# Layer 0 of batches 6 and 7 as fp32 matmuls of words, with new orders of the first three pairs

## The chip, the cores and the metric

The kernel runs on one core of a Trainium2 chip. The metric is the device time of one execution in microseconds (us), as the median of several runs. The engines are TensorE (PE in the profile, with its weight loads as PEld), VectorE (DVE), ScalarE (ACT), GpSimd (POOL) and SyncE (SP). SP and POOL issue the DMAs here and compute next to nothing.

## The reference

There are 32 batches. x of a batch has 128 rows and 2048 columns, in fp32.

```
# layer 0: each batch picks one of 16 matrices of 128x128
W = weights[condition]
x = x + einsum('bct,bcd->bdt', x, W)
# layer 1: a linear layer 2048 -> 2048 and gated low-rank experts
base = einsum('btd,od->bto', x, W)
logits = einsum('btd,ed->bte', x, Wr) + bias     # 8 experts
gates = softmax over the 2 best experts
h = einsum('btd,erd->bter', x, A)                # rank 16 for each expert
x = x + base + 2.0 * einsum('bter,bte,eor->bto', h, gates, B)
```

Layer 0's product and the added x become one product, since the kernel adds the identity to each 128x128 matrix. The same is done for W of layer 1.

## The kernel before

**Layer 1.** Two batches form a pair, so there are 16 pairs. The activations of a pair are a 2x2 block matrix (A11, A12, A21, A22: a batch by half of the inner dimension), and the weights of half of the outputs are another. They are multiplied by seven block products, M1, M2, M6, M5, M7, M4 and M3 in that order for all pairs but the last, over sums of blocks (S1 to S4 of the activations, T1 to T4 of the weights). Each operand is held as two fp16 parts, high and low, so that one product step k is three fp16 matmuls of 128x512, and a product has eight steps k = 0 to 7. M1 and M2 of the very first pair are plain fp32 matmuls instead. The first half of the outputs is computed for all pairs (about the first 832 us, f = 0), the second half after it (f = 1) from parts that were spilled to DRAM.

**Layer 0** turns x of a batch into blocks. `layer0(b, gs)` issues group g of batch b: four 128x128 tiles of the transposed product into one of three PSUM banks, `raw[n % 3]` with n = 4b + g. For the batches below `PLAIN` (6) a tile is one fp32 matmul of x as loaded with the matrix. For the others x and the matrix are first split into fp16 parts by `split_x` (four ACTIVATEs of ACT at L849, four scalar_tensor_tensors of DVE at L1273 and some small work), and a tile is three fp16 matmuls. A group may start when the bank it takes has been read (`bank_freed`).

**Scales.** The parts need scales by powers of two that come from bounds of the data. For each batch ACT sums |x| (`bound_x`, L835), DVE takes the maximum (`top_x`, L1219), PE turns it across the partitions (`turn_x`, L712 and L713), DVE joins it (`join_x`, L1225), PE spreads it (`spread_x`, L717) and DVE takes it in (`scale_x`, L1233). The reads of the raw banks into `full` (`split_a1`, `split_a2`: L897, L915) need the result of both batches of a pair.

**Gates.** `route(b)` is 48 matmuls of batch b (L606), `gates(b)` 12 small instructions of DVE (first L1393) and one of ACT (`exponentials`, L956), `turn_gated(b)` a transpose of PE (L702), `split_gated(b)` a copy of ACT (L964) and a subtraction of DVE (L1418). The three kinds of PE transposes share one bank, ps_g, and wait for each other's readers.

**Weights.** In the first pair the weights of layer 1 are split in 28 `pieces` of 1024 elements a partition: ACT writes the high part (L1021) and DVE the low one (L1448); ACT may be two pieces ahead of DVE. The first pair's products wait for the pieces that they read. M1 and M2 of the second pair read the last eight. From then on POOL loads the other half of the weights for its bounds (`next_bound`, L1033).

**Order.** Every engine has its own queue, written out by hand for the first three pairs (0, 1, 2), with numbers that say between which steps k of a product something stands; from pair 3 (`LATER`) a loop has a fixed pattern. An engine waits for semaphores in the order of its queue, and what stands behind a waiting instruction waits too. SP's queue holds all loads of x (`load_half`, L332) and of layer-0 matrices (`load_matrix`, L313), the spills (L338, L344) and the stores. `load_matrix(b)` waits until the batch b - 2, which has the same buffer, is through layer 0 (for b from PLAIN + 2 on until the split of the matrix is done); `load_half(b, 0)` waits, for 2 < b < PLAIN + 2, for the bound of batch b - 1, which uses the place as scratch.

## Time and profile before

| | |
|---|---|
| median of 3 runs | 1524.8 us (1523.8 to 1525.24) |
| profiled execution, its own time | 1525.77 us |
| span of the profiled execution | 1524.0 us |
| PE busy in the span | 1469.4 us, 96% |
| DVE busy | 677.9 us, 44% |
| ACT busy | 557.2 us, 37% |
| POOL busy | 106.4 us, 7% |
| mean granted clock | 0.988 |

The span goes from the first to the last instruction; the 1.77 us between it and the run's own time lie around it. The shares are means over stages with different limits, so each stage has to be read by itself. A granted clock of 1.00 is TensorE's full 2.4 GHz, 0.50 is 1.2 GHz.

### The profile page before, as it was taken

To read this page: it belongs to the slowest core of one execution; us is meant where nothing else is said; L and a number is where in the kernel's file an instruction comes from. 1 tells how busy PE (TensorE), PEld (TensorE's weight loads), DVE (VectorE), ACT (ScalarE), POOL (GpSimd) and SP (SyncE) were. 2 spreads that over 40 slices of the span, in tenths; PEclk is the share of its full clock that TensorE was granted. 3 is DMA by queue.
4 is the path that set the end of the run, shared out by engine and by line. 5 is a ranking of instruction groups with operands and counts; after the bars stand their busy time and mean duration, and the time that the engine had idled before them with its cause. 6 is when DMAs were issued, how large, how long until landed. Compare 5 with 4: busy or idle time off the path is not lost.

```text
span 1524.0 us, 22616 instructions
## 1 busy us (share of the span) xinstructions
PE 1469.4 (96%) x8856; PEld 766.4 (50%) x8856; DVE 677.9 (44%) x1548; ACT 557.2 (37%) x1007; POOL 106.4 (7%) x161
## 2 busy tenths in 40 slices
PE   3788999999999999999999999999999999999999
PEld 2445655656555555555555544444444444444444
DVE  5996567776876786778776410000000000000000
ACT  5776666465655565565555210000000000000000
POOL 0000001111111111121110000000000000000000
PEclk8898999999999999999999999999999999999999
DMA  9227556455544554564552493444344444434430
GB/s 331 92 71 254 196 198 244 155 174 188 201 159 141 203 188 151 177 197 162 172 189 111 146 348 128 128 128 124 120 126 128 128 128 128 122 122 126 128 125 28
DMA packets 89546, 242.47 MB, mean 159 GB/s; under 512 B 10306, under 2 KB 18242, under 8 KB 89186
## 3 DMA queue, kind: packets, MB, share of 16 engines
q1 hardware_dynamic: 79282, 209.50, 40.9%
q0 software_dynamic: 10160, 31.53, 7.1%
q8 instruction: 71, 1.16, 0.3%
q14 instruction: 33, 0.27, 0.1%
HBM read 135.74 MB, written 105.25 MB: 158 GB/s over the span
## 4 chain that ended last, share of the span: by engine, by line
PE 53%; DVE 1%; ACT 0%; DMA 0%; issue 0%; ACTq 0%; DVEq 0%
PE bank_x L676 16%; PE bank_z L676 14%; PE raw L676 11%; PE bank_y L676 6%; PE ps_ra L606 1%; PE bank_x L624 1%; PE raw L588 1%; PE bank_z L624 1%; PE bank_y L624 1%; PE raw L624 1%; DMA w_spill<-wall 0%; DVE x_ring L1273 0%; ACT wall L1045 0%; DVE comb L1357 0%; DVE wall L1475 0%
## 5 line engine op out<-in xcount | busy, mean ns | idle before, releaser
L676 PE MATMUL bank_x<-wall,comb 128*128 128x512 f16 x2280 | 512.2, 379 | 0.0
L676 PEld LDWEIGHTS bank_x<-wall,comb 128*128 128x128 f16 x2280 | 220.6, 98 | 257.4 <-issue 0.2
L676 PE MATMUL bank_z<-wall,comb 128*128 128x512 f16 x1536 | 344.7, 380 | 0.0
L676 PEld LDWEIGHTS bank_z<-wall,comb 128*128 128x128 f16 x1536 | 150.3, 98 | 178.5 <-issue 1.9
L1434 DVE SCALAR_TENSOR_TENSOR out_sb<-bank_z,back,out_sb 128x512 f32<-128x512 f32 x32 | 23.9, 748 | 426.7 <-PE bank_z L624 426.7
L676 PE MATMUL raw<-wall,comb 128*128 128x512 f16 x768 | 171.0, 379 | 0.0
L676 PE MATMUL bank_y<-wall,comb 128*128 128x512 f16 x744 | 170.1, 381 | 0.0
L676 PEld LDWEIGHTS raw<-wall,comb 128*128 128x128 f16 x768 | 75.1, 98 | 90.6
L676 PEld LDWEIGHTS bank_y<-wall,comb 128*128 128x128 f16 x744 | 70.8, 98 | 82.2 <-issue 1.0
L542 POOL DMA_DIRECT2D w_spill<-wall x112 | 75.8, 679 | 508.0 <-DVE wall L1475 501.8
L606 PE MATMUL ps_ra<-ra_parts,comb 128*128 128x136 f16 x1536 | 99.8, 227 | 6.4 <-DVE ra_parts L1519 6.0
L606 PEld LDWEIGHTS ps_ra<-ra_parts,comb 128*128 128x128 f16 x1536 | 95.8, 100 | 9.8 <-DVE ra_parts L1519 6.1
L849 ACT ACTIVATE x_ring<-x_ring,x_scale 128x512 f16<-128x512 f32 x104 | 71.8, 714 | 67.5 <-DVE x_ring L1273 67.5
L1003 ACT ACTIVATE full<-bank_x,back 128x512 f32<-128x512 f32 x9 | 6.2, 687 | 200.6 <-PE bank_x L624 200.6
L588 PE MATMUL raw<-wc_parts,x_ring 128*128 128x128 f16 x1248 | 75.6, 219 | 4.0 <-ACT full L897 3.7
L1273 DVE SCALAR_TENSOR_TENSOR x_ring<-x_ring,x_scale 128x512 f16<-128x512 f32 x104 | 75.6, 747 | 7.0 <-ACT x_ring L849 3.7
L588 PEld LDWEIGHTS raw<-wc_parts,x_ring 128*128 128x128 f16 x1248 | 71.7, 98 | 8.6 <-issue 4.7
L835 ACT ACTIVATE x_ring<-x_ring 128x512 bf16<-128x512 f32 x120 | 73.7, 619 | 3.8 <-DMA x_ring<-x 3.8
L1003 ACT ACTIVATE full<-raw,back 128x512 f32<-128x512 f32 x8 | 5.5, 687 | 181.0 <-PE raw L624 181.0
L956 ACT ACTIVATE rt<-rt 128x8 f32<-128x8 f32 x32 | 6.6, 208 | 156.5 <-DVE rt L1399 156.5
L1428 DVE SCALAR_TENSOR_TENSOR out_sb<-bank_y,back,out_sb 128x512 f32<-128x512 f32 x32 | 23.9, 748 | 86.3 <-PE bank_y L624 86.3
L1475 DVE SCALAR_TENSOR_TENSOR wall<-wall,w_scale 128x256 f16<-128x256 f32 x96 | 45.8, 479 | 25.4 <-ACT wall L1045 24.3
(171 smaller groups left out, 1315.4 us busy)
## 6 DMA issues: line engine op xcount, KB each, us to landing
x_spill<-comb SPq DMA_DIRECT2D x105, 512.0 KB, 4.0
comb<-x_spill SPq DMA_DIRECT2D x105, 512.0 KB, 3.4
x_ring<-x SPq DMA_DIRECT2D x64, 512.0 KB, 5.6
out<-out_sb SPq DMA_DIRECT2D x111, 256.0 KB, 4.3
w_spill<-wall POOLq DMA_DIRECT2D x112, 128.0 KB, 2.6
wall<-w_spill SPq DMA_DIRECT2D x7, 2048.0 KB, 10.1
wall<-wT SPq DMA_DIRECT2D x8, 1024.0 KB, 10.8
wall<-wT POOLq DMA_DIRECT2D x8, 1024.0 KB, 7.1
```

The lines of the kernel that those rows point to most:

```text
L542: pool.dma_start(w_spill[NEXT_BLOCKS[what], k].rearrange("p (h n) -> p h n", h=2) [:, :, half * HN:(half + 1) * HN], ring[:, n % 2]).then_ ...
L588: mm = nc.tensor.matmul(raw[n % 3][:, i * P:(i + 1) * P], x_part(b, g, left)[:, i * P:(i + 1) * P], wc_parts[:, b % 2, right, :], start=(l ...
L606: mm = nc.tensor.matmul(ps_ra[:, 0:RA], left, ra_parts[:, k, right, :], start=(k == 0 and part + right == 0), stop=(k == K - 1 and part == 1))
L624: mm = nc.tensor.matmul(into, stationary[:, side, left, :], parts[:, c, right, :], start=False, stop=(left == 1), skip_group_check=True)
L676: mm = nc.tensor.matmul(into[:], left, tile[:, right * NQ:(right + 1) * NQ], start=(opens and k == 0 and part + right == 0), stop=(k == KH ...
L835: nc.scalar.activation(idle, x_words(b, i), ACT.Abs, accum_out=x_sums[:, i:i + 1]).then_inc(x_sums_in, 1)
L849: nc.scalar.activation(x_part(b, i, 0), x_words(b, i), ACT.Copy, scale=x_scale[:, 0:1]).then_inc(x_high_in, 1)
L1003: nc.scalar.activation(into, source_x(f, q)[:], ACT.Copy, scale=scale_back(f, q)).then_inc(c21_in, 1)
L1273: nc.vector.scalar_tensor_tensor(x_part(b, i, 1), x_words(b, i), x_scale[:, 0:1], x_part(b, i, 0), ALU.mult, ALU.subtract).then_inc(x_low_ ...
L1428: nc.vector.scalar_tensor_tensor(slot11, bank_y[:], scale_back(f, q), slot11, ALU.mult, ALU.add).then_inc(c11_in, 1)
L1434: nc.vector.scalar_tensor_tensor(slot12, bank_z[:], scale_back(f, q), slot12, ALU.mult, ALU.add).then_inc(c12_in, 1)
L1475: nc.vector.scalar_tensor_tensor(ring[:, n % 2, 1, :], source_of(n), w_scale[:, W1:W1 + 1], ring[:, n % 2, 0, :], ALU.mult, ALU.subtract). ...
```

## The change

`PLAIN` goes from 6 to 8. Batches 6 and 7 no longer have `split_x`; their layer 0 is 16 fp32 matmuls each instead of 48 fp16 ones. The waits of the loads that are bound to PLAIN move with it: `load_matrix` of 8 and 9 now waits for layer 0 of batch 6 and 7, `load_half` of 8 and 9 for the bounds of 7 and 8, and the first `split_x`, that of batch 8, waits for all of layer 0 of batch 7. The hand-written orders of pairs 0 to 2 change on SP, PE, ACT and DVE. What they issue stays the same but for the splits.

```diff
-PLAIN = 6
+PLAIN = 8
...
@@ SP, pair 0 and 1
-            spill(0, S2)
             load_matrix(3)
-            store22(0, 0)
             load_matrix(4)
             spill(0, A12)
             store11(0, 0)
             spill(0, S1)
+            spill(0, S3)
             spill(0, A22)
+            spill(0, S2)
             load_half(4, 0)
-            spill(0, S3)
+            store22(0, 0)
+            load_half(4, 1)
+            store21(0, 0)
+            spill(1, A11)
             spill_gated(0)
-            load_half(4, 1)
-            spill(1, A11)
-            store21(0, 0)
-            spill(0, S4)
+            store12(0, 0)
             load_half(5, 0)
...
             load_half(7, 0)
             load_matrix(7)
+            spill(1, S4)
             load_half(7, 1)
-            spill(1, S4)
-            load_matrix(8)
+            spill_gated(1)
             spill(1, S1)
-            spill_gated(1)
@@ PE
-            product(0, 0, M1, {5: lambda: (layer0(1, (2,)), layer0(1, (3,)))})
-            product(0, 0, M2, {2: lambda: turn_gated(0, 2, 3), 4: lambda: route(1)})
-            product(0, 0, M6, {4: lambda: turn_gated(1, 2, 3)})
+            product(0, 0, M1, {1: lambda: layer0(1, (2,)), 4: lambda: turn_gated(0, 2, 3), 5: lambda: layer0(1, (3,))})
+            product(0, 0, M2, {4: lambda: route(1)})
+            product(0, 0, M6, {7: lambda: turn_gated(1, 2, 3)})
...
-            layer0(2, (3,))
-            product(0, 0, M3, {5: lambda: layer0(3, (0,))})
+            product(0, 0, M3, {4: lambda: layer0(2, (3,)), 5: lambda: layer0(3, (0,))})
...
-            product(0, 1, M2, {1: lambda: route(3), 3: lambda: turn_x(4, 3, 3), 5: lambda: (spread_x(4), turn_gated(3, 5, 3))})
+            product(0, 1, M2, {1: lambda: turn_gated(2, 4, 3), 2: lambda: route(3), 4: lambda: turn_x(4, 3, 3), 5: lambda: (spread_x(4), turn_gated(3, 5, 3))})
...
-            product(0, 2, M1, {5: lambda: layer0(6, (0,))})
-            route(5)
+            product(0, 2, M1, {2: lambda: turn_gated(4, 7, 3), 7: lambda: route(5)})
@@ ACT, pair 2
             split_s3(2)
-            split_x(6)
             next_bound(5)
+            split_gated(4)
             split_a22(2)
             bound_x(7)
             split_s1(2)
-            split_gated(4)
@@ DVE, pair 0
             split_s2(0)
-            pieces(4, 1)
+            pieces(4, 2)
             gates(1)
             make_s4(0)
             low_s1(0)
-            pieces(5, 2)
+            pieces(6, 1)
             split_gated(1)
             pieces(7, 2)
             top_x(2)
...
             join_x(3)
-            pieces(13, 1)
             finish22(0, 0)
-            pieces(14, 1)
+            pieces(13, 2)
             scale_x(3)
```

In PE's queue, from the end of M2 of pair 0 (L668, bank_y) over M6 (bank_x) into M5 (bank_z), stood before:

```order
L668 MATMUL bank_y<-wall,comb 128x512 x4
L624 MATMUL bank_y<-b_parts,gated_parts 128x512 x3
L676 MATMUL bank_x<-wall,comb 128x512 x12
L702 MATMUL ps_g<-ident,gated 128x128
L676 MATMUL bank_x<-wall,comb 128x512 x12
L676 MATMUL bank_z<-wall,comb 128x512 x12
L712 MATMUL ps_g<-ident,x_top 1x128
```

and now:

```order
L668 MATMUL bank_y<-wall,comb 128x512 x4
L624 MATMUL bank_y<-b_parts,gated_parts 128x512 x3
L676 MATMUL bank_x<-wall,comb 128x512 x21
L702 MATMUL ps_g<-ident,gated 128x128
L676 MATMUL bank_x<-wall,comb 128x512 x3
L676 MATMUL bank_z<-wall,comb 128x512 x12
L712 MATMUL ps_g<-ident,x_top 1x128
```

The transpose of batch 1's gated rows (L702) stands three steps k later in M6; `turn_x` of batch 2 (L712) stands where it stood.

In DVE's queue, in pair 1, from the end of `make_s2` (L1359) to the start of the gates of batch 3 (L1393), stood before (L1434 is `finish12` of pair 0, L1375 `low_s1`):

```order
L1357 SCALAR_TENSOR_TENSOR comb<-raw,evac,comb 128x4x128
L1359 SCALAR_TENSOR_TENSOR full<-raw,evac,full 128x512
L1434 SCALAR_TENSOR_TENSOR out_sb<-bank_z,back,out_sb 128x512
L1375 TENSOR_TENSOR comb<-full,comb 128x8x128
L1393 TENSOR_SCALAR rt<-expert_no,lang_f 128x8
```

and now, with line numbers five lower:

```order
L1352 SCALAR_TENSOR_TENSOR comb<-raw,evac,comb 128x4x128
L1354 SCALAR_TENSOR_TENSOR full<-raw,evac,full 128x512
L1370 TENSOR_TENSOR comb<-full,comb 128x8x128
L1429 SCALAR_TENSOR_TENSOR out_sb<-bank_z,back,out_sb 128x512
L1413 TENSOR_TENSOR gated_parts<-ps_g,gated_parts 128x128
L1388 TENSOR_SCALAR rt<-expert_no,lang_f 128x8
```

The subtraction of batch 2's gated rows (L1413, before L1418) now stands ahead of the gates of batch 3; it stood behind them.

In ACT's queue, in pair 2, from `finish21` of pair 1 (L1003) to `next_bound(6)`, stood before:

```order
L1003 ACTIVATE out_sb<-bank_x,back 128x512
L924 ACTIVATE comb<-full 128x8x128
L849 ACTIVATE x_ring<-x_ring,x_scale 128x512 x4
L1033 ACTIVATE wall,w_sums<-wall 128x2048
L931 ACTIVATE comb<-raw,evac 128x4x128 x2
L835 ACTIVATE x_ring,x_sums<-x_ring 128x512 x4
L840 ACTIVATE wc_size<-wc_in 128x128
L939 ACTIVATE comb<-full 128x8x128
L964 ACTIVATE gated_parts<-ps_g 128x128
```

and now, with line numbers three lower:

```order
L1000 ACTIVATE out_sb<-bank_x,back 128x512
L921 ACTIVATE comb<-full 128x8x128
L1030 ACTIVATE wall,w_sums<-wall 128x2048
L961 ACTIVATE gated_parts<-ps_g 128x128
L928 ACTIVATE comb<-raw,evac 128x4x128 x2
L832 ACTIVATE x_ring,x_sums<-x_ring 128x512 x4
L837 ACTIVATE wc_size<-wc_in 128x128
L936 ACTIVATE comb<-full 128x8x128
```

The split of batch 6 (L849) is gone, and the copy of batch 4's gated rows (L961, before L964) stands ahead of `split_a22` (L928) and `bound_x(7)` (L832) instead of behind them.

## Rows read from the trace of the kernel before

**Rows 1.** The page: busy time of the engines over the span.

```profile
PE 1469.4 (96%) x8856; PEld 766.4 (50%) x8856; DVE 677.9 (44%) x1548; ACT 557.2 (37%) x1007; POOL 106.4 (7%) x161
```

**Rows 2.** Busy time by stretch: start:end, length, engines, granted clock, DMA share, GB/s.

```profile
100.00:150.00 50.00, 41.18 (x267) 25.66 (x265) 37.15 (x66) 36.60 (x55) 3.04 (x4) 0.90 0.69 231
150.00:200.00 50.00, 49.95 (x357) 30.49 (x356) 29.33 (x81) 32.03 (x54) 2.99 (x4) 1.00 0.55 189
```

**Rows 3.** PE's timeline, 161 to 189 us: start, duration, what, [idle before it].

```profile
161.29 1.05 PE L584 MATMUL raw<-wc_in,x_ring 128*128 128x128 f32 x8
162.18 2.10 PE L676 MATMUL bank_x<-wall,comb 128*128 128x512 f16 x9
...
187.60 0.83 PE L588 MATMUL raw<-wc_parts,x_ring 128*128 128x128 f16 x12
188.27 2.11 PE L676 MATMUL bank_x<-wall,comb 128*128 128x512 f16 x9
```

**Rows 4.** The page's groups: busy and mean ns | idle before; split of x.

```profile
L849 ACT ACTIVATE x_ring<-x_ring,x_scale 128x512 f16<-128x512 f32 x104 | 71.8, 714 | 67.5 <-DVE x_ring L1273 67.5
L1273 DVE SCALAR_TENSOR_TENSOR x_ring<-x_ring,x_scale 128x512 f16<-128x512 f32 x104 | 75.6, 747 | 7.0 <-ACT x_ring L849 3.7
```

**Rows 5.** PE's timeline, 84 to 118 us.

```profile
84.24 0.27 PE L712 MATMUL ps_g<-ident,x_top 128*1 128x128 f32 x1 [1.81 <-DVE x_top L1219]
...
84.59 3.80 PE L676 MATMUL bank_z<-wall,comb 128*128 128x512 f16 x9
...
94.51 0.27 PE L712 MATMUL ps_g<-ident,x_top 128*1 128x128 f32 x1
...
117.27 2.04 PE L584 MATMUL raw<-wc_in,x_ring 128*128 128x128 f32 x8 [5.51 <-ACT full L897]
```

**Rows 6.** Busy time by stretch, 86 to 88 us (columns as in Rows 2).

```profile
86.00:88.00 2.00, 2.00 (x6) 0.60 (x4) 1.99 (x4) 2.00 (x5) 0.00 (x0) 0.50 0.00 0
```

**Rows 7.** ACT's timeline, 77 to 79 us.

```profile
77.29 0.28 ACT L964 ACTIVATE gated_parts<-ps_g 128x128 f16<-128x128 f32 x1 [1.59 <-PE ps_g L702]
77.46 1.14 ACT L1021 ACTIVATE wall<-wall,w_scale 128x1024 f16<-128x1024 f32 x1
```

**Rows 8.** DVE's timeline, 79 to 118 us.

```profile
79.05 2.47 DVE L1448 SCALAR_TENSOR_TENSOR wall<-wall,w_scale 128x1024 f16<-128x1024 f32 x2
...
94.97 0.41 DVE L1225 TENSOR_REDUCE x_more<-ps_g 1x2 f32<-1x256 f32 x1 [2.62 <-PE ps_g L713]
...
96.87 0.73 DVE L1441 SCALAR_TENSOR_TENSOR out_sb<-bank_x,back,out_sb 128x512 f32<-128x512 f32 x1
...
103.51 13.81 DVE L1448 SCALAR_TENSOR_TENSOR wall<-wall,w_scale 128x1024 f16<-128x1024 f32 x11 [0.53 <-ACT wall L1021]
```

**Rows 9.** PE's timeline, 138 to 145 us: M2 of pair 1.

```profile
138.56 0.27 PE L712 MATMUL ps_g<-ident,x_top 128*1 128x128 f32 x1 [2.42 <-DVE gated_parts L1418]
...
141.85 0.45 PE L702 MATMUL ps_g<-ident,gated 128*128 128x128 f32 x1 [0.46 <-DVE x_pow L1233]
142.09 2.42 PE L676 MATMUL bank_y<-wall,comb 128*128 128x512 f16 x9
```

**Rows 10.** DVE's timeline, 134 to 142 us.

```profile
134.42 1.22 DVE L1375 TENSOR_TENSOR comb<-full,comb 128x1024 f16<-128x1024 f32 x1
135.55 0.23 DVE L1393 TENSOR_SCALAR rt<-expert_no,lang_f 128x8 f32<-128x8 f32 x1
...
138.13 0.28 DVE L1418 TENSOR_TENSOR gated_parts<-ps_g,gated_parts 128x128 f16<-128x128 f32 x1
139.01 0.41 DVE L1225 TENSOR_REDUCE x_more<-ps_g 1x2 f32<-1x256 f32 x1 [0.60 <-PE ps_g L713]
```

**Rows 11.** SP's timeline (issues), 72 to 106 us.

```profile
72.69 0.33 SPq L338 DMA_DIRECT2D x_spill<-comb  x1
...
105.78 0.35 SPq L313 DMA_DIRECT2D wc_in<-w  x1
```

**Rows 12.** ACT's timeline, 190 to 192 us: the copy of batch 4's gated rows.

```profile
191.64 0.28 ACT L964 ACTIVATE gated_parts<-ps_g 128x128 f16<-128x128 f32 x1 [0.39 <-DMA g_spill<-gated_parts]
```

More of the change, by code:

```diff
@@ L423, in _ @@
             spill(1, S2)
+            spill(0, S4)
             spill(1, A12)
             load_half(6, 0)
+            store11(0, 1)
             spill(1, S3)
-            store11(0, 1)
+            load_matrix(6)
             load_half(6, 1)
-            load_matrix(6)
             store21(0, 1)
@@ L432, in _ @@
             load_matrix(7)
+            spill(1, S4)
             load_half(7, 1)
-            spill(1, S4)
-            load_matrix(8)
+            spill_gated(1)
             spill(1, S1)
-            spill_gated(1)
             load_half(8, 0)
             spill(2, A11)
+            spill(2, S2)
             spill(2, A12)
-            spill(2, S2)
             store22(0, 1)
             spill(2, A22)
+            spill(2, S3)
+            load_matrix(8)
             spill(2, S1)
@@ L770, in _ @@
             layer0(5, (1,))
-            product(0, 1, M4, {2: lambda: (route(4), turn_x(6, 4, 3)), 6: lambda: (layer0(5, (2,)), spread_x(6))})
+            product(0, 1, M4, {2: lambda: (route(4), turn_x(6, 4, 3)), 6: lambda: layer0(5, (2,))})
+            spread_x(6)
             layer0(5, (3,))
-            turn_gated(4, 7, 3)
             product(0, 1, M3)
-            product(0, 2, M1, {5: lambda: layer0(6, (0,))})
-            route(5)
-            product(0, 2, M2, {1: lambda: (turn_x(7, 5, 3), layer0(6, (1,))), 2: lambda: spread_x(7), 7: lambda: layer0(6, (2,))})
+            product(0, 2, M1, {2: lambda: turn_gated(4, 7, 3), 7: lambda: route(5)})
+            product(0, 2, M2, {1: lambda: (turn_x(7, 5, 3), layer0(6, (0,)), layer0(6, (1,))), 2: lambda: spread_x(7), 7: lambda: layer0(6, (2,))})
             product(0, 2, M6, {3: lambda: layer0(6, (3,)), 4: lambda: turn_gated(5, 8, 3)})
@@ L781, in _ @@
             route(6)
-            layer0(7, (0,))
+            layer0(7, range(0, 2))
             spread_x(8)
-            layer0(7, range(1, 3))
-            product(0, 2, M4, {2: lambda: layer0(7, (3,)), 3: lambda: turn_w(3, 9, 6)})
-            product(0, 2, M3, {2: lambda: spread_w(3)})
+            product(0, 2, M4, {2: lambda: (layer0(7, (2,)), layer0(7, (3,))), 3: lambda: turn_w(3, 9, 6)})
+            product(0, 2, M3)
+            spread_w(3)
             for p in range(LATER, NP - 1):
@@ L1060, in _ @@
             bound(7, 7, 2)
[L1061 removed]
             split_a2(0)
[L1063 removed]
+            scale_a1(0, A11)
             pieces(0, 1)
+            scale_a1(0, A12)
+            pieces(1, 1)
             exponentials(0)
[L1066 to L1067 removed]
             split_s3(0)
@@ L1085, in _ @@
             bound_x(3)
-            pieces(12, 2)
+            pieces(12, 1)
             snap5(0, 0)
-            pieces(14, 3)
+            pieces(13, 4)
             split_a1(1, (A11,))
@@ L1143, in _ @@
             finish21(0, 2)
+            bound_x(9)
             split_s1(3)
-            bound_x(9)
             for p in range(LATER, NP - 1):
@@ L1666, in _ @@
             join_x(2)
-            pieces(10, 1)
+            pieces(10, 2)
+            scale_x(2)
+            plain_x(2)
             finish11(0, 0)
-            plain_x(2)
-            pieces(11, 1)
-            scale_x(2)
             top_x(3)
@@ L1690, in _ @@
             make_s2(1)
+            low_s1(1)
             finish12(0, 0)
-            low_s1(1)
+            split_gated(2)
             gates(3)
-            split_gated(2)
             join_x(4)
             scale_x(4)
+            plain_x(4)
             split_gated(3)
             split_s2(1)
-            plain_x(4)
             make_s4(1)
@@ L1730, in _ @@
             low_s1(2)
-            split_x(7)
+            split_gated(5)
+            plain_x(7)
             finish11(0, 2)
-            split_gated(5)
+            top_x(8)
             low_a1(3, A12)
-            top_x(8)
             finish22(0, 2)
```

49 lines of the change are left out of this document (21 added, 28 removed).

## The prediction

> **What bounds the kernel now.** I read the page first: PE is busy for 96% of the span and no other engine for half of it [rows 1]. Then the table by stretch: from 150 us on PE is busy for 49.95 of 50 us at a granted clock of 1.00, while DVE and ACT have some 20 us of slack in each 50 [rows 2]. There every added microsecond of PE is a microsecond of the kernel, and work taken from DVE or ACT gives nothing by itself. Before 150 us it is otherwise: between 100 and 150 us PE is busy for only 41.18 us and the mean clock is 0.90 [rows 2]. So I read PE's timeline there for its holes. Three matter: 1.81 us before `turn_x(2)`, which waits for DVE's `top_x(2)`, 5.51 us at 117.27, where group 1 of batch 3 needs a bank that ACT reads late [rows 5], and 2.42 us at 138.56, where `turn_x(4)` waits for DVE's `split_gated(2)` [rows 9]. A hole costs more than itself: after the first one nine matmuls take 3.80 us [rows 5], against 2.11 us elsewhere [rows 3], and the clock granted at 86 to 88 us is 0.50, the level of 1.2 GHz [rows 6]; after the third, nine take 2.42 us [rows 9]. Behind the first two holes stands DVE, which from 79 to 117 us is all but continuously in the weight pieces; its longest wait there is 2.62 us for `turn_x(3)`, and its last eleven pieces take 13.81 us in a row [rows 8].
>
> **Part 1, fp32 instead of three fp16 matmuls, batches 6 and 7.** From start to start a group of fp32 takes 162.18 - 161.29 = 0.89 us and a group of fp16 188.27 - 187.60 = 0.67 us, both at full clock [rows 3]. Two batches have eight groups: 8 x 0.22 = **+1.8 us** on PE, all of it after 187 us, where PE has no hole to hide it. The busy times of the records would say the opposite (8 records of fp32 at a mean of 0.275 us against 12 at 0.219), but records of pipelined matmuls overlap, so starts decide. The Trainium skill (FP8 and Floating Point Precision, TensorE Precision Notes) says that a true fp32 product makes four passes through the array. By that 16 x 4 passes stand against 48, a third more PE time, and the rows agree with it (0.89 / 0.67 = 1.33). What the splits cost ACT and DVE goes: 8 x 0.714 = 5.7 us and 8 x 0.747 = 6.0 us [rows 4]. That lies beside a PE that is never idle there, so it is worth 0; PE stays next.
>
> The moved waits. The split of batch 8 now waits for the end of batch 7's layer 0. By PE's new order that makes it 1 to 2 us later, and what stands behind it on ACT and DVE (the sums of pair 3) with it; PE reads those only after M1 of pair 3, more than 4 us later, so I price it at 0, at most 1. `load_half(9, 0)` waits for `bound_x(8)`, but it waited for PE's group 1 of batch 7 even later than that: 0.
>
> **Part 2, up to 118 us.** Ahead of M1 things are exchanged among engines that then wait for the same loads; I find M1's start unchanged, to 0.3 us. In the first pair `turn_gated(1)` goes from step 4 of M6 to step 7. Three steps are nine matmuls, 2.11 us as a record [rows 3] less 0.16 us of overlap, 1.95 us. ACT's `split_gated(1)`, which waited for it already, began at 77.29 with piece 6 right behind it [rows 7], so both come 1.95 us later, and piece 6's high part ends at 80.5. DVE now has pieces 4 and 5 ahead of `gates(1)`, and comes to piece 6 at 79.8: it waits 0.7 us. It gains 0.5 us, since the gates no longer wait for ACT's exponentials; ACT's next pieces are late by 0.2. So `top_x(2)` is 0.4 to 0.5 us late, and so are PE's hole and all behind it. Next, `finish22(0, 0)` stood one piece behind `join_x(3)`, at 96.87 [rows 8], and M7 had then ended; now it stands right behind the join and finds M7 unfinished: 0.5 us more. DVE's eleven last pieces start at about 104.5 instead of 103.51 [rows 8], and the hole of 117.27 ends about **1.0 us later**. Both ends: -2.3 (DVE's 2.62 us wait for PE nearly goes, if PE runs M5 and M7 earlier and warm) to +1.5.
>
> **Part 3, 118 to 145 us.** In pair 1 `split_gated(2)` now stands ahead of `gates(3)` on DVE, and `low_s1` ahead of `finish12`. The gates take from 135.55 to 138.13 [rows 10]; without them the gated rows are ready at about 135.9 (on the old clock of events) and `turn_x(4)` doesn't wait: PE comes to it at 136.1, as before. But `spread_x(4)` stands one step later and needs `join_x(4)`, which is behind the gates, from 138.4 on; it takes 0.8 us, so PE waits from 137.1 to 139.2, and until 139.7 for `scale_x(4)`. The wait is not gone but stands one step later, with one step more done. The last three steps of M2 start at 139.85 instead of 142.09 [rows 9]: -2.2 us. The clock takes part of it back. Before, these nine matmuls took 2.42 us [rows 9], since six others had already run slowly; now they come right behind the hole. If they run as those after the first hole, they take 3.8 us [rows 5], 1.4 more: **-0.9 us** net (bounds -2.2, if the clock stays up, and 0).
>
> **Sum.** +1.0 - 0.9 + 1.8 = +1.9 us. The profiled execution took 1525.77 us, span and 1.77 us around it; that gives 1527.7. It lies 0.97 us above the median of the runs shown, so against the median the forecast is 1524.8 + 1.9 = **1526.7 us**.
>
> **Rivals.** (a) *The holes shrink and the clock stays up.* For it: the slow stretch after the first hole cost 3.80 - 1.95 = 1.85 us for a hole of 1.81 us [rows 5], and one trace doesn't settle how the clock answers a hole of about that length; a warm M5 brings `turn_x(3)` forward, and with it DVE's pieces by up to 2.3 us. Against it: by my walk that hole gets longer, not shorter. With the lower end of part 2, and -0.9 to -2.2 in part 3: 1.8 - 2.3 - 0.9 = -1.4, 1523.4 us, down to 1522.1.
>
> (b) *ACT blocks behind the copy of batch 4's gated rows.* It is slower than before. `split_gated(4)` has been put ahead of `split_a22(2)` and `bound_x(7)` on ACT. It needs the bank of the previous pair's gated rows to be spilled, and in the trace that spill landed only at 191.6 us, with ACT waiting 0.39 us for it [rows 12]. At that landing `split_a22` would start at 191.9, after it DVE's low part, which route(5)'s second half reads: PE would stand still for some 4 us from 190.4 on and then run slowly for 1.85 us as after the first hole: +5.9 over the forecast, 1532.6 us. Against it: SP's new order issues this spill some 2 us sooner and with one 512 KB transfer fewer ahead; I expect it at 187 to 188. It decides from about 188.5 on.
>
> (c) *SP's queue behind `load_matrix(4)`.* That load waits for the last group of batch 2, and now stands behind `load_matrix(3)` and ahead of the spill of S2, which was issued at 72.69, 33 us before the matrix at 105.78 [rows 11]. The group itself moves from behind M4 into M3, step 4, so the load comes at 108.8. A burst of 4 MB then goes out at once. ACT needs S2's place at 120.9 and x of batch 4 at 122. At the stretch's mean of 231 GB/s [rows 2] 4 MB take 17 us; that mean has pauses in it, so I expect less, about 12. With 17, ACT's `bound_x(4)` and the exponentials behind it are 3 to 4 us late and `gates(2)` with them: +2.5, 1529.2 us.
>
> **How the numbers follow.** Forecast 0.45 (1525.2 to 1528.0), (a) 0.33 (1521 to 1525), (b) 0.07, (c) 0.15. A measurement of this kernel can tell about 0.2% from no change, 3.05 us: faster means under 1521.75, slower over 1527.85. (a) reaches below that only with every bound at its lower end, or with a gain that my walk misses; half of it for that: faster 0.17. Slower: (b), most of (c) and 0.05 of the forecast: 0.24. Same: 0.59. The range leaves out the lowest tenth, under 1521.3, and (b) with the end of (c), over 1530.0.
>
> **What would show it.** In the profile of the changed kernel: groups of batches 6 and 7 as fp32 records 0.89 us apart; no PE hole between 150 and 260 us (a hole near 190 is (b)); the hole at 117 us ending at 118 to 118.5; no wait of PE for L1418's successor before `turn_x(4)`, but 2.1 us before `spread_x(4)` and a clock of 0.50 after it; ACT waiting for x or for S2's spill near 121 us if (c) holds. PE's total busy time should rise by 1 to 3 us. What would make it wrong: another start of M1 than 52.7 us, or a first hole under 1 us.

## The result and the profile after

The changed kernel takes 1530.85 us as a median of 7 runs (1528.51 to 1532.73); the kernel before, run beside it, 1525.24 us (1522.89 to 1527.74). The ratio is 1.0033, with an interval of 1.0023 to 1.0043: 5.6 us more. The forecast was 1.9 us more, and its range ended at 1530.0. The profiled execution has a span of 1529.1 us, against 1524.0.

The page of the kernel after, busy time of the engines [rows 1 before]:

```profile
PE 1471.4 (96%) x8824; PEld 769.0 (50%) x8824; DVE 671.1 (44%) x1534; ACT 552.2 (36%) x999; POOL 106.4 (7%) x161
```

PE is busy for 2.0 us more, inside the forecast 1 to 3 us, but that is partly luck: a slow clock lengthens busy time too, and in the second pair of traces (after_again, before_again, below) the difference is 1473.1 against 1468.4, 4.7 us. DVE and ACT lose 6.8 and 5.0 us. The other 3.1 us of the span are idle time.

Busy time by stretch in the kernel after (start:end, length, the engines, granted clock, DMA share, GB/s), for [rows 2] and [rows 6]:

```profile
100.00:150.00 50.00, 40.25 (x261) 24.94 (x260) 35.81 (x63) 35.21 (x53) 3.04 (x4) 0.90 0.70 244
150.00:200.00 50.00, 49.01 (x331) 29.81 (x330) 25.90 (x73) 28.34 (x49) 2.99 (x4) 1.00 0.52 177
86.00:88.00 2.00, 2.00 (x12) 0.80 (x10) 2.00 (x2) 2.00 (x6) 0.00 (x0) 1.00 0.00 0
```

The row of 150 to 200 us is the news. Before, PE was idle for 0.05 us of it; now it is idle for 0.99.

PE's timeline in the kernel after, its gaps up to 145 us and what follows them [rows 5, 9]:

```profile
79.61 2.76 PE L676 MATMUL bank_z<-wall,comb 128*128 128x512 f16 x12 [0.60 <-DVE comb L1370]
...
83.97 0.27 PE L712 MATMUL ps_g<-ident,x_top 128*1 128x128 f32 x1 [1.59 <-DVE x_top L1214]
...
84.32 2.12 PE L676 MATMUL bank_z<-wall,comb 128*128 128x512 f16 x9
...
92.55 0.27 PE L712 MATMUL ps_g<-ident,x_top 128*1 128x128 f32 x1
...
115.89 2.04 PE L584 MATMUL raw<-wc_in,x_ring 128*128 128x128 f32 x8 [5.93 <-ACT full L894]
...
136.08 0.27 PE L712 MATMUL ps_g<-ident,x_top 128*1 128x128 f32 x1 [1.04 <-DVE gated_parts L1413]
...
139.25 0.17 PE L717 MATMUL ps_g<-x_most,down_row 1*128 1x2 bf16 x1 [2.00 <-DVE x_most L1222]
139.88 0.30 PE L702 MATMUL ps_g<-ident,gated 128*128 128x128 f32 x1 [0.45 <-DVE x_pow L1228]
140.01 3.24 PE L676 MATMUL bank_y<-wall,comb 128*128 128x512 f16 x9
143.05 1.40 PE L624 MATMUL bank_y<-b_parts,gated_parts 128*128 128x512 f16 x3
```

The nine matmuls behind the gap at 84 us take 2.12 us here and 3.80 before: the clock stayed at 1.00. The wait of 2.00 us before `spread_x(4)` is the forecast one, and so are the slow matmuls after it. But `turn_x(4)` still waits 1.04 us. Ahead of the gap at 84 us a second one has come, 0.60 us for DVE's `low_s1` (L1370), with no cost by itself: `turn_x(2)` waits for `top_x(2)` in any case.

PE's timeline in the kernel after, from 190 to 216 us, where the kernel before has no gap:

```profile
190.97 1.59 PE L606 MATMUL ps_ra<-ra_parts,comb 128*128 128x136 f16 x24 [0.77 <-DVE comb L1352]
...
200.03 1.05 PE L584 MATMUL raw<-wc_in,x_ring 128*128 128x128 f32 x8
200.92 0.81 PE L676 MATMUL bank_y<-wall,comb 128*128 128x512 f16 x3
...
209.11 5.35 PE L676 MATMUL bank_z<-wall,comb 128*128 128x512 f16 x24 [0.55 <-DVE comb L1370]
```

The pair L584/L676 is a group of fp32: 200.92 - 200.03 = 0.89 us, as in [rows 3]. A gap costs 0.17 us more than its row says, since the records of matmuls in a row overlap by about that much. The releaser of the gaps is DVE, and DVE waits for ACT. ACT's timeline in the kernel after shows what ACT waits for [rows 12]:

```profile
187.88 0.28 ACT L961 ACTIVATE gated_parts<-ps_g 128x128 f16<-128x128 f32 x1 [5.89 <-DMA g_spill<-gated_parts]
...
204.47 1.06 ACT L898 ACTIVATE comb<-full 128x1024 f16<-128x1024 f32 x1 [3.57 <-DMA x_spill<-comb]
...
213.80 0.69 ACT L984 ACTIVATE out_sb<-bank_x,back 128x512 f32<-128x512 f32 x1 [3.21 <-DMA out<-out_sb]
```

The first is rival (b): the spill landed at about 187.85, where it was expected (187 to 188), and ACT stood still for it. The second is a spill of A11 that SP issued behind a half of x of batch 8. The third is a store that SP issued behind the spill of S1, whose low part DVE made late after that; but x1 and x7 wait for this store as long (3.99 and 4.42 us) without a gap of PE.

**How to compare.** Over a whole trace the shifts mix the change with the clock. So I take PE's `turn_x` instructions as milestones, which stand in every trace (each is one execution), and count from the start of M1. Stretch A goes from M1 to `turn_x(3)`, B to `turn_x(5)`, C to `turn_x(9)`, D to `turn_x(31)`. All in us, each worked out from the start times of PE's timeline:

```
kernel                              A       B       C       D
before                            41.80   59.15   90.29  570.21
before_again                      40.00   58.51   90.48  572.22
x1 old orders, fp32               39.78   59.74   92.30  571.98
x5 old pairs 0-1, new pair 2      42.15   59.47   94.24  570.35
x4 new pairs 0-1, old pair 2      42.44   60.25   90.29  570.24
after                             39.96   60.40   94.65  571.66
after_again                       39.97   60.42   94.17  572.26
x2 new orders, fp16               40.01   61.11   95.42  571.80
x3 after, gated copy back         39.97   61.13   95.12  571.75
x6 after, spill first             42.56   60.39   93.31  570.28
x7 after, both                    40.44   61.29   92.30  571.65
x11 after, split_gated(2) first   42.31   57.75   97.96  571.66
x8 early                          39.53   49.13  108.63  570.60
x9 bounds later                   41.85   49.12   93.48  570.83
x10 two gaps                      39.51   49.12   91.34  570.62
```

A is 39.5 to 40.4 or 41.8 to 42.6 and D is 570.2 to 570.8 or 571.6 to 572.3, with old orders and new alike. These are the clock's steps (last section; after's own D is another matter, told under what stays open). Only B and C tell of the change, and in B the clock takes part too: the two traces of before differ by 0.6 us in it.

### The profile page after: what moved, and what is told of

It reads as the page before. It is cut to its first block, busy times and chain, and to the rows that moved or that the text cites. A ratio compares the mean times of both kernels' runs of the same rounds, so it can differ in the third digit from the quotient of the medians.

```text
span 1529.1 us, 22527 instructions
## 1 busy us (share of the span) xinstructions
PE 1471.4 (96%) x8824; PEld 769.0 (50%) x8824; DVE 671.1 (44%) x1534; ACT 552.2 (36%) x999; POOL 106.4 (7%) x161
## 3 DMA queue, kind: packets, MB, share of 16 engines
q8 instruction: 71, 1.16, 0.3%
## 4 chain that ended last, share of the span: by engine, by line
PE 52%; DVE 1%; ACT 0%; issue 0%; DMA 0%; ACTq 0%; DVEq 0%
PE bank_x L676 16%; PE bank_z L676 14%; PE raw L676 11%; PE bank_y L676 6%; PE ps_ra L606 1%; PE bank_x L624 1%; PE raw L588 1%; PE bank_z L624 1%; PE bank_y L624 1%; PE raw L624 1%; DMA w_spill<-wall 0%; DVE x_ring L1268 0%; DVE comb L1352 0%; ACT wall L1042 0%; DVE wall L1470 0%
## 5 line engine op out<-in xcount | busy, mean ns | idle before, releaser
L676 PE MATMUL bank_x<-wall,comb 128*128 128x512 f16 x2280 | 512.2, 379 | 0.2 <-ACT out_sb L984 0.2
L676 PEld LDWEIGHTS bank_x<-wall,comb 128*128 128x128 f16 x2280 | 220.6, 98 | 258.1 <-issue 1.4
L676 PE MATMUL bank_z<-wall,comb 128*128 128x512 f16 x1536 | 343.0, 379 | 1.1 <-DVE comb L1370 1.1
L676 PEld LDWEIGHTS bank_z<-wall,comb 128*128 128x128 f16 x1536 | 149.9, 98 | 179.3 <-DVE comb L1370 2.1
L676 PE MATMUL raw<-wall,comb 128*128 128x512 f16 x768 | 171.0, 379 | 0.0
L676 PE MATMUL bank_y<-wall,comb 128*128 128x512 f16 x744 | 170.1, 381 | 0.0
L676 PEld LDWEIGHTS raw<-wall,comb 128*128 128x128 f16 x768 | 75.1, 98 | 90.7
L676 PEld LDWEIGHTS bank_y<-wall,comb 128*128 128x128 f16 x744 | 70.8, 98 | 82.2 <-issue 1.0
L846 ACT ACTIVATE x_ring<-x_ring,x_scale 128x512 f16<-128x512 f32 x96 | 66.3, 714 | 66.7 <-DVE x_ring L1268 65.2
L832 ACT ACTIVATE x_ring<-x_ring 128x512 bf16<-128x512 f32 x120 | 73.8, 620 | 9.8 <-DMA x_ring<-x 9.6
L588 PE MATMUL raw<-wc_parts,x_ring 128*128 128x128 f16 x1152 | 69.0, 219 | 4.8 <-ACT full L894 4.5
L1268 DVE SCALAR_TENSOR_TENSOR x_ring<-x_ring,x_scale 128x512 f16<-128x512 f32 x96 | 69.7, 746 | 4.4 <-ACT x_ring L846 1.3
L588 PEld LDWEIGHTS raw<-wc_parts,x_ring 128*128 128x128 f16 x1152 | 65.9, 98 | 8.4 <-issue 5.5
```

Source lines behind the costliest of these rows:

```text
L588: mm = nc.tensor.matmul(raw[n % 3][:, i * P:(i + 1) * P], x_part(b, g, left)[:, i * P:(i + 1) * P], wc_parts[:, b % 2, right, :], start=(l ...
L676: mm = nc.tensor.matmul(into[:], left, tile[:, right * NQ:(right + 1) * NQ], start=(opens and k == 0 and part + right == 0), stop=(k == KH ...
L832: nc.scalar.activation(idle, x_words(b, i), ACT.Abs, accum_out=x_sums[:, i:i + 1]).then_inc(x_sums_in, 1)
L846: nc.scalar.activation(x_part(b, i, 0), x_words(b, i), ACT.Copy, scale=x_scale[:, 0:1]).then_inc(x_high_in, 1)
L1268: nc.vector.scalar_tensor_tensor(x_part(b, i, 1), x_words(b, i), x_scale[:, 0:1], x_part(b, i, 0), ALU.mult, ALU.subtract).then_inc(x_low_ ...
```

## The experiments

**x1: fp32 alone.** The kernel before with `PLAIN = 8` and its own orders. The `split_x` calls of batches 6 and 7 are gone, and `load_matrix(8)`, which now needs batch 6 through layer 0, stands later.

```diff
-PLAIN = 6
+PLAIN = 8
@@ SP
-            load_matrix(8)
             spill(1, S1)
...
             spill(2, A22)
+            load_matrix(8)
```

> Only the fp32 layer 0 of batches 6 and 7 on the old orders of all engines (the two splits gone, the load of matrix 8 moved behind the spill of A22 of pair 2, without which SP would block). Theory 1 (each of 8 groups costs 0.22 us more on PE, the old orders keep PE without holes in pair 2): +1.8 us over before, PE busy +1.8 us, no new hole of PE between 150 and 260 us. Rival 2 (the loss of the change comes with the fp32 batches and their moved waits themselves): +5 us, with holes of PE after 185 us here too.

**x2: the orders alone.** The kernel after with `PLAIN = 6` and the four `split_x` calls back in their old places.

> Only the new orders, with batches 6 and 7 split in fp16 parts as before (the splits put back on ACT and DVE). Theory 1 (orders cost: ACT waits for the spill of the gated rows ahead of split_a22 of pair 2, and more holes follow): +3 us or more over before, with PE's hole at route(5) as large as in the changed kernel, and larger since ACT and DVE have 6 us more work here. Rival 2 (the fp32 batches are the loss): -1 to +1 us.

**x4 and x5: the orders in two halves.** x4 has the new orders up to the start of pair 2 and is the kernel before from there on; x5 is the other way about, with fp32.

> The new orders for pairs 0 and 1 alone; pair 2 and the fp16 batches 6 and 7 as before. In the changed kernel PE was 0.71 us ahead of before at turn_x(5), about 153 us. Theory 1 (the early orders keep that gain to the end, and pair 2's orders lose it): -0.7 us against before (-1.5 to 0). Rival 3 (the early orders only shift work, and PE is late again by pair 2 whatever its order): 0 to +1.5 us.

> The old orders for pairs 0 and 1, the new ones for pair 2 with fp32 batches 6 and 7. Theory 1: +1.8 us for PE's fp32 groups and about +2.4 us of holes in pair 2 (0.8 before the second half of route(5), 0.7 before M5, 0.4 before M7), plus up to 1.4 us in the loop: +4 to +6 us over before, more than the changed kernel. Rival 3 (it is the pairs 0 and 1 that make pair 2 late): at most +2 us, without these holes.

Measured beside a before of 1525.61 us:

```
x1  1528.93 us, ratio 1.0014 [0.9999, 1.0028]
x2  1530.09 us, ratio 1.0026 [1.0015, 1.0037]
x4  1526.64 us, ratio 1.0005 [0.9995, 1.0014]
x5  1528.42 us, ratio 1.0016 [1.0007, 1.0025]
```

The intervals overlap, so the traces have to tell them apart. By the letter of the expectations the runs say: x1 +3.3 us where its theory had +1.8, with an interval from -0.1 to +4.3; x2 +4.5, as its theory had it; x4 +1.0, which is its rival; x5 +2.8, between its theory's +4 and its rival's +2.

In C, fp32 alone costs 92.30 - 90.29 = 2.0 us (1.8 against the second trace of before, whose C is 90.48), without one gap in pair 2. x5 has 1.9 us more than x1, in the gaps at 191 and 209 us (0.62 and 0.70): this is the new order of pair 2. x4 has nothing more in C. In B the four traces with the old orders stand at 59.2 on average (58.51 to 59.74) and the seven with the new ones (without x11) at 60.7 (60.25 to 61.29): 1.5 us for the orders of pairs 0 and 1. x2 shows a thing that I hadn't thought of. Without fp32 the new order of pair 2 costs 5.1 us in C (one trace), not 1.9: the splits of x, which I had priced at 0 because PE never waits there, seem to count where ACT is late. PE's timeline of x2:

```profile
191.72 1.59 PE L606 MATMUL ps_ra<-ra_parts,comb 128*128 128x136 f16 x24 [0.88 <-DVE comb L1354]
...
215.56 6.38 PE L676 MATMUL bank_x<-wall,comb 128*128 128x512 f16 x21 [2.05 <-ACT out_sb L984]
```

Of the 5.1 us, 1.7 are the slow clock behind the second gap (these 21 matmuls take 6.38 us and 4.69 in after), which another execution may not have. The rest, 3.4, against 2.1 for after over x1 leaves 1.3 us that the absent splits give back. The runs agree with about 1 us: x2's median is 0.8 us under after's, where fp32 alone would have set after 2.0 us higher.

**x3, x6 and x7: two lines of pair 2.** Each takes the kernel after and moves one line, x7 both. x3:

```diff
@@ ACT
-            split_gated(4)
             split_a22(2)
             bound_x(7)
             split_s1(2)
+            split_gated(4)
```

x6:

```diff
@@ SP
-            load_half(8, 0)
             spill(2, A11)
+            load_half(8, 0)
```

> After, with one line moved on ScalarE: split_gated(4) behind split_s1(2) again, as before the change, so that the load it needs is not waited for. Theory (the added time of the pair is made of waits of the new order): ScalarE's 5.89 us wait for g_spill at 187.88 goes, VectorE's 4.90 us wait behind it too, and TensorE's 0.94 us ahead of the product that needs route(5)'s work; the two later gaps (0.72 at 209.11, 0.35 at 214.64) come from a transfer and stay. Time 0.8 to 1.0 under after's, about 1529.9. Rival (another link of the pair, ScalarE being late in any case): the 0.94 gap stays within 0.3 and the time within 0.3 of after's.

> After, with one line moved on SyncE: spill(2,A11) ahead of load_half(8,0), so that the packed rows it stores don't queue behind the next matrix's half. Theory: ScalarE's 3.57 us wait for x_spill at 204.47 goes, and TensorE's gaps of 0.72 (209.11) and 0.35 (214.64) with it; the gap of 0.94 at 190.97 stays. Time about 1.1 under after's, 1529.7. Rival (load_half(8,0) is then late instead): x_top(8) of VectorE or turn_x(8) waits, and the time is within 0.4 of after's or above.

> After, with both lines moved (split_gated(4) back on ScalarE, spill(2,A11) first on SyncE). Theory: all three gaps of the pair go, together 2.0; between turn_x(5) and turn_x(9) only the 1.8 of the fp32 groups is left over before's. Time 1528.6, ratio to before 1.0020. Rival (the gaps hide one another: the order of the pair's later pieces costs as much by itself): 1529.8 or more, with new gaps after 195.

Measured beside a before of 1525.88 us:

```
x3  1531.12 us, ratio 1.0035 [1.0021, 1.0049]
x6  1530.74 us, ratio 1.0028 [1.0017, 1.0039]
x7  1528.97 us, ratio 1.0013 [1.0005, 1.0022]
```

x3 missed. In the expectations the gaps stand 0.17 us larger than in the rows (0.94, 0.72 and 0.35 for 0.77, 0.55 and 0.18). The gap at 191 went as expected, but a larger one took its place. PE's timeline of x3:

```profile
210.01 5.35 PE L676 MATMUL bank_z<-wall,comb 128*128 128x512 f16 x24 [2.64 <-DVE comb L1370]
```

PE came to that product earlier and waited for the same late spill of A11: C is 95.12, no better than after. In x6 the gaps at 209 and 214 are gone (C 93.31), and the one ahead of route(5)'s work is left at 0.51. Its median, though, is only 0.1 us under after's, which by the letter speaks for the rival (1529.7 was expected); no gap of PE at `turn_x(8)` came, which is how the rival was to work, and against the kernel before beside it x6 has 4.9 us where after has 5.6. In x7 no gap is listed between 150 and 260 us, and C is 92.30, the value of x1; its median, 1528.97, is near the 1528.6 expected. So two lines hold the whole loss of pair 2. Against the mean of after's two traces (94.41) x3 gives +0.7 us, x6 -1.1 and both together -2.1: the late spill hides the copy's wait, and the copy's move is worth something (1.0) only once the spill has moved.

**x11: the wait before turn_x(4).** In B the new orders lose 1.5 us where I had forecast a gain. DVE's timeline in the kernel after:

```profile
133.80 0.74 DVE L1429 SCALAR_TENSOR_TENSOR out_sb<-bank_z,back,out_sb 128x512 f32<-128x512 f32 x1
135.64 0.29 DVE L1413 TENSOR_TENSOR gated_parts<-ps_g,gated_parts 128x128 f16<-128x128 f32 x1 [1.10 <-ACT gated_parts L961]
```

and ACT's there:

```profile
133.44 1.91 ACT L1030 ACTIVATE wall<-wall 128x2048 f32<-128x2048 f32 x1 [2.73 <-DMA wall<-wT]
135.35 0.26 ACT L961 ACTIVATE gated_parts<-ps_g 128x128 f16<-128x128 f32 x1
```

ACT's copy of the gated rows stands behind `next_bound(1)`, which waits for a load of the other half's weights. That load is part of a chain: POOL's load, ACT's pass, POOL's next load. Its first link, POOL's issue (L535) and ACT's pass, in POOL's and ACT's timelines of the kernel before:

```profile
117.62 0.80 POOL L535 DMA_DIRECT2D wall<-wT  x1 [114.01 <-DVE wall L1448]
125.30 1.91 ACT L1033 ACTIVATE wall<-wall 128x2048 f32<-128x2048 f32 x1 [0.64 <-DMA wall<-wT]
```

and in those of the kernel after:

```profile
116.23 0.79 POOL L535 DMA_DIRECT2D wall<-wT  x1 [112.61 <-DVE wall L1443]
125.67 1.91 ACT L1030 ACTIVATE wall<-wall 128x2048 f32<-128x2048 f32 x1 [1.81 <-DMA wall<-wT]
```

The link takes 9.44 us instead of 7.68. In the four traces with the old orders of pairs 0 and 1 it takes 7.45 to 7.75, in the eight with the new ones 9.16 to 9.50. SP's new order sends pair 0's spills at once behind `load_matrix(4)`, the burst of rival (c), and from 115 to 120 us the DMA share is 0.94 (0.91 in after_again) where before has 0.66 (0.61 in before_again). No run has SP's order alone, so that the burst delays the load is not shown; that the pass holds the copy is what x11 takes up.

```diff
@@ ACT
-            next_bound(1)
             split_gated(2)
+            next_bound(1)
```

> After, with one line moved on ScalarE: split_gated(2) ahead of next_bound(1), which waits for a load of the weights. Theory (part 3 of the prediction failed at turn_x(4): VectorE's split_gated(2) was ready to go at 134.54 but waited 1.10 us for ScalarE's copy, which stood behind the pass of the weights at 133.44): VectorE's wait goes, turn_x(4) no longer waits (1.04 before), the gates and spread_x(4) come 1.0 to 1.1 earlier, and turn_x(5) stands 99.2 to 99.7 us behind the start of M1 where it stood 100.36 and 100.39 in after's two traces; time about 1.0 under after's. Rival (the part's loss is the granted clock behind the holes, not the wait): the wait goes, but turn_x(5) stays at 100.0 or more behind M1, and the time within 0.4 of after's.

Measured: 1529.02 us, ratio 1.0018 [1.0008, 1.0028]. DVE's wait and the one of `turn_x(4)` are gone, and B is 57.75, 2.7 us shorter. By the letter of the expectation `turn_x(5)` stands 100.06 us behind M1, which was to speak for the rival; but 42.31 of that is A, where this trace had the slow clock (1.8 us or more). From `turn_x(3)` on the theory holds, with more than the wait: the clock of 135 to 145 us is 1.00 where after has 0.83. Then, in this trace, more than that was given back: C is 97.96, 3.5 over after's. PE's timeline of x11:

```profile
161.37 1.37 PE L584 MATMUL raw<-wc_in,x_ring 128*128 128x128 f32 x8 [2.23 <-ACT full L894]
```

The gap costs 2.2 us and the slow clock behind it 1.8; the gaps of pair 2 are smaller than after's. ACT's read of the bank (L894) came late because `next_bound(3)` stands ahead of ACT's part of S4 (`split_s4`), and DVE's work on that part and on the scale stands between it and the read. ACT's timeline of x11:

```profile
155.32 1.91 ACT L1030 ACTIVATE wall<-wall 128x2048 f32<-128x2048 f32 x1 [3.65 <-DMA wall<-wT]
```

The chain goes through one buffer, with 8 to 12 us a link. A PE that is earlier meets it. The median of x11's runs is 1.8 us under after's all the same, more than the 1.0 of the theory, so other executions may have given back less; no trace shows it.

**x8: a new order of pairs 0 and 1.** The gap at 117 us (5.5 to 5.9 us) is in all kernels so far. This one takes the kernel before and does the reads of the raw banks of pair 1 ahead of the last eight weight pieces. On SP all spills of pair 0 stand ahead of its first two stores and of the loads of batch 4. The other engines, cut to the core:

```diff
@@ PE
-            product(0, 1, M1, {3: lambda: layer0(3, (3,)), 6: lambda: turn_gated(2, 4, 3)})
-            product(0, 1, M2, {1: lambda: route(3), 3: lambda: turn_x(4, 3, 3), 5: lambda: (spread_x(4), turn_gated(3, 5, 3))})
-            product(0, 1, M6, {5: lambda: layer0(4, (0,))})
+            product(0, 1, M1, {6: lambda: layer0(3, (3,))})
+            product(0, 1, M2, {1: lambda: turn_gated(2, 4, 3), 7: lambda: route(3)})
+            product(0, 1, M6, {1: lambda: turn_x(4, 3, 3), 3: lambda: layer0(4, (0,)), 6: lambda: spread_x(4), 7: lambda: turn_gated(3, 5, 3)})
@@ ACT
-            pieces(17, 11)
-            finish21(0, 0)
+            pieces(17, 3)
             split_a1(1, (A12,))
+            finish21(0, 0)
+            pieces(20, 8)
...
+            next_bound(1)
+            next_bound(2)
             next_bound(3)
             split_s4(1)
@@ DVE
-            pieces(17, 11)
+            pieces(17, 3)
             split_a1(1)
+            pieces(20, 8)
```

> Before (fp16 everywhere), with pair 0 alone in another order: the splits of A11(1), A12(1) and finish21(0,0) some ten pieces earlier on VectorE and ScalarE, the seven spills of pair 0 ahead of the stores and of load_matrix(4) on SyncE, and turn_gated(2), turn_x(4), spread_x(4) one product later on TensorE. Theory (the holes of the second pair are waits on VectorE's and ScalarE's work that sits too late in their rows): the 5.51 us hole at 117.27 and the stretch at clock 0.50 behind it go, the shift at turn_x(5) is -3 to -8 us and stays to the end, time 1517 to 1522. Rival (the hole is set by the transfers of pair 0, whatever the rows say): the same idle time shows up under a DMA's name at another piece of the same pair, shift -1 to +1, time 1524.5 to 1526.5.

Measured: 1536.01 us, ratio 1.0059 [1.0045, 1.0073], slower than both. Yet B is 49.13, ten us shorter: the gap of 117 us and its slow clock are gone. All of it, and 8 us more, is lost in C, nearly all in one gap. PE's timeline of x8:

```profile
165.78 2.04 PE L584 MATMUL raw<-wc_in,x_ring 128*128 128x128 f32 x8 [16.61 <-ACT full L897]
```

ACT's timeline of x8 gives the cause:

```profile
151.96 1.91 ACT L1033 ACTIVATE wall<-wall 128x2048 f32<-128x2048 f32 x1 [8.35 <-DMA wall<-wT]
...
159.74 1.91 ACT L1033 ACTIVATE wall<-wall 128x2048 f32<-128x2048 f32 x1 [5.78 <-DMA wall<-wT]
```

I had left three of the chain's passes in a row, ahead of the pair's own work. Both the theory (1517 to 1522) and the rival missed.

**x9 and x10: the chain spread out.** x9 is x8 with each pass moved back to where its load has landed, and the four steps that need the last of them some pieces later (on PE and DVE, not shown).

```diff
@@ ACT
             exponentials(3)
+            next_bound(1)
             split_gated(3)
             bound_x(5)
             snap2(0, 1)
-            next_bound(1)
-            next_bound(2)
-            next_bound(3)
...
             split_a1(2)
+            next_bound(2)
...
             split_a2(2)
+            next_bound(3)
...
             split_a22(2)
+            next_bound(4)
```

> The early order of x8_early again, with ScalarE's eight next_bound passes spread so that each stands behind its own load (x8's third and fourth stood ahead of split_s4(1) and held it from 143 to 162), and the four steps on the next matrix's scale (top_next, join_w, turn_w(3), spread_w(3)) some pieces later. Theory (x8 was 12 us ahead of before at the second pair's turn_x(5) and lost 18 us to that one wait): the hole of 16.61 us is gone, the shift at turn_x(5) is -11 to -13 and at least -6 is left at turn_x(9); time 1512 to 1520. Rival (a later bound of the pair, the transfers of x and of the words, holds it where before stood): shift within 2 us of before's from turn_x(7) on, time 1523.5 to 1527.

Measured: 1518.7 us, ratio 0.9952 [0.9939, 0.9966]. That is the theory's time. C falls from 108.63 to 93.48; behind `next_bound(1)` no pass waits for its load any more, `turn_x(5)` is 10.1 us ahead of before's (11 to 13 expected), `turn_x(9)` 6.9. Two gaps are left in C. PE's timeline of x9:

```profile
203.65 4.69 PE L676 MATMUL bank_x<-wall,comb 128*128 128x512 f16 x21 [1.43 <-ACT out_sb L987]
...
226.90 0.17 PE L732 MATMUL ps_g<-w_diag,ones 8*128 8x1 bf16 x1 [1.35 <-DVE w_diag L1294]
```

x10 moves a line for each.

```diff
@@ SP
             store22(0, 1)
+            store12(0, 1)
             spill(2, A22)
             spill(2, S1)
-            store12(0, 1)
@@ DVE
             low_s3(3)
-            make_s1(3)
             join_w(3, W1, 1)
+            make_s1(3)
```

> x9_bounds_later with the two new gaps of its trace taken up: SyncE issues store12(0,1) ahead of spill(2,A22) and spill(2,S1), where it stood behind the wait for the S1 rows while ScalarE's snap2 waited for the store (2.50 us, TensorE 1.43 at 203.65); and VectorE does join_w(3) ahead of make_s1(3) (TensorE 1.35 at 226.90). Theory (each of the gaps is one wait with one cause): both go, 2.8 us, time 1515.5 to 1517 where the granted clock behaves as in x9's trace. Rival (make_s1(3), 0.7 later on VectorE, or the spills, 0.4 later on SyncE, is late for the next step of its pair): a gap of 0.5 to 1.5 beside them comes up, time 1517.5 to 1519.

Measured: 1514.91 us, ratio 0.9932 [0.9918, 0.9945]: 10.7 us faster than the kernel before. The first gap is gone, the second is 0.15, and the rival's kind of gap did come up beside it, at 0.48. C is 2.1 us shorter than in x9; the medians differ by 3.8, and the time is below the theory's 1515.5, which no trace accounts for. Busy time by stretch in x10 (columns as above):

```profile
100.00:150.00 50.00, 47.30 (x324) 29.11 (x323) 39.29 (x75) 36.98 (x58) 2.29 (x3) 1.00 0.52 177
```

PE is busy for 47.30 us where before had 41.18 and after 40.25. This kernel keeps fp16 for batches 6 and 7.

**after_again and before_again.** One more execution of each kernel under the profiler.

> The changed kernel once more, to see which of its gaps come back. Theory: pair 2's three gaps (0.9, 0.7, 0.35) and the +1.8 of the fp32 groups come back within 0.3; whether the granted clock falls behind the holes at 84, 136 and 461 may differ, and with it up to 2 us either way. Rival (the gaps of pair 2 are chance too): one or more of the three missing.

> The kernel before once more. Theory: no gap between 150 and 260 again; the shift against its first trace moves by up to 2 us at the holes of 84 and 461 alone, where the granted clock falls or not. Rival (the order before has chance gaps of its own): gaps over 0.3 between 150 and 260.

After took 1529.66 us and before 1525.29. After's gaps of pair 2 came back as 0.40, 0.50 and 0.32 us (0.77, 0.55 and 0.18 in its first trace), and C was 94.17. All three are there. The first is 0.57 by the count of the expectation, which had 0.9 and allowed 0.3. Before had none in pair 2 again. PE's timeline of before_again:

```profile
83.89 0.27 PE L712 MATMUL ps_g<-ident,x_top 128*1 128x128 f32 x1 [1.81 <-DVE x_top L1219]
...
84.24 2.12 PE L676 MATMUL bank_z<-wall,comb 128*128 128x512 f16 x9
```

This is the kernel before, with the same gap of 1.81 us as in [rows 5], and the clock did not fall: the warm M5 that after showed is not shown to be an effect of the change. In all, the clock fell there in 3 of the 8 traces with the new orders of pair 0, and in 3 of the 7 with the old.

## Why the prediction was wrong, point by point

**What bounds the kernel.** Right for PE, wrong in its corollary. That PE is idle for only 0.05 us in a stretch [rows 2] says that the others are in time there in the order of before, not how much in time each one is. ACT was 0.39 us late for a transfer already [rows 12].

**Part 1, the arithmetic.** Right: forecast +1.8, and fp32 alone takes 1.8 to 2.0 us in C (x1, and x7 against before). The Trainium skill (FP8 and Floating Point Precision, TensorE Precision Notes) has the true fp32 product as four passes; the trace agrees here too, with 0.89 us a group against 0.67. That the splits' removal is worth 0 holds for the old order (x1) but it seems not for the new one, where x2 puts it at about 1 us, by its median and by its trace without the slow clock.

**The moved waits of part 1.** Right: put at 0, at most 1. x1 and x7 have them, and in C nothing but the 1.8 to 2.0 us of fp32.

**"No PE hole between 150 and 260 us".** This is the step that failed most. The sum has no term for the new order of pair 2, so it stands at 0; measured 1.9 to 2.1 us (x5 against x1; after against x7). I had seen the first of its two causes as rival (b), worked out the landing rightly (187 to 188, in fact 187.85), and then set a threshold of 188.5 below which it would cost nothing. But ACT waited 5.89 us for it with a raw bank's read behind it, and PE stood still for 0.77 us at that landing. In after_again, where the landing is 0.55 us earlier by the distance to `turn_x(5)`, it was 0.40: the cost had begun already below the threshold. The second cause, `spill(2, A11)` behind `load_half(8, 0)` on SP, is in no part of the prediction: of SP's moves in pair 2 I weighed the spill of the gated rows only.

**Part 2, +1.0.** Right in sign, half in size. With the clock up in both, the eleven last pieces start 49.54 us behind M1 in after and 49.00 in before_again, and the gap of 117 us ends 63.30 against 62.77 behind it: +0.5. That is the step of `finish22`, for which DVE indeed waited 0.62 us. The other step, `top_x(2)` 0.4 to 0.5 us late, didn't come: DVE's wait for piece 6 was 0.20 us and not 0.7, and `top_x(2)` stands 31.17 us behind M1 against 31.21. Against before's own trace the part looks like a gain of 1.3 us (63.30 against 64.56), but that is the clock. The other traces with the clock up agree: after_again, x2 and x3 have 63.30 to 63.35, x1 with the old orders 62.55.

**Part 3, -0.9.** Wrong sign. The move of the wait to `spread_x(4)` came as told, 2.00 us for a forecast 2.1, and so did the price of the clock: the last three steps of M2 take 3.24 us and the three matmuls behind them 1.40 instead of 0.81. What failed is "`turn_x(4)` doesn't wait": it waits 1.04 us. The forecast had the gated rows ready at 135.9 and PE there at 136.1, and they were ready at 135.93 and `turn_x(4)` began at 136.08; but that it fits is luck. PE had come at 135.04, with a clock that stayed up and a gap at 117 us that ended 1.4 us earlier. The walk took the time of the gated rows from the old trace, while counted from the end of that gap the pass ahead of ACT's copy starts 17.55 us behind in after (17.57 in after_again) and 16.20 and 15.88 in before's traces. In x4 and x6, where PE was late by the slow clock, the wait is there too (0.94 and 0.89). From the end of the gap at 117 us to `turn_x(5)` after takes 37.06 and 37.08 us, before 36.39 and 35.74: +0.7 to +1.3. x11 takes that wait out and gains 2.7 in B, of which the wait is 1.0 and the clock behind it most of the rest.

**Sum.** With the sizes measured (fp32, the order of pair 2, part 2, part 3) 1.9 + 2.0 + 0.5 + 1.0 = 5.4 us, against 5.6 in the medians. Each term is good to some tenths at best, and A and D are left out, so the closeness is luck in part. Rival (a) didn't come: the warm clock at 84 us came, but before_again has it too. Rival (b) did, at about an eighth of its price (0.77 of 5.9 us). Rival (c) held in its first half only: SP did stand behind the matrix until 106.9 us, and ACT waited 1.16 us for x of batch 4 at 121, but no gap of PE followed there. Its burst may have cost something elsewhere: the load of the weights that takes 1.8 us longer is the one at the head of the chain that holds `turn_x(4)`.

**What stays open.** In after's first trace PE has 1.58 us of gaps from 350 to 375 us (0.78 in after_again, 0.20 to 0.53 in the others with its orders), which makes its D 571.66 though the clock stayed up at 460; I have no run that says why. Nor has a run SP's new order of pairs 0 and 1 alone. And x5's runs put it 2.8 us over before (1.1 to 3.8), where its trace has 3.9 in C; the traces are one execution each.

## What to carry to other kernels

In a hand-ordered kernel a stretch without a gap says that every queue is in time, not that there is slack: before an instruction moves past another in a queue, take the landing of each transfer that either waits for, and count what stands behind the wait. Where two waits feed the same engine, undoing one can show nothing (x3); undo both before a cause is dismissed. And when an early stage is made faster, look for the chain of loads that runs on its own cadence beside it, and spread its waits first (x8 to x9 was 17 us for seven moved passes and four shifted steps).
